# An own opening for the first chunk of an SSM and mixture-of-experts block, and x loaded once

## The edit

Chunk 0 no longer runs stage A as the others do, but its own program `opening`, in which nearly every product has a bank of its own; VectorE makes dt times x there, and the silu of z is moved to the next step. The weights arrive under two semaphores instead of one, and their preparation is ordered by first use. TensorE begins with five products of zeros. The rows of the first 8 scans are fetched ahead of the store of the second half. x of a chunk stays in one of four places, and the residual reads it there; its second load is gone.

```diff
 DRB = 3
+KEEP = 4
 BIG = 3.0e38
+BEFORE = 5
...
-SP_AT = dict(xt=11, store=13, residual=19, spread00=17, spread10=21, spread01=24, spread11=31)
+SP_AT = dict(xt=11, store=13, spread00=17, spread10=21, spread01=24, spread11=31)
...
-        xt = sb("xt", [P, TT, P])
+        xt = sb("xt", [P, KEEP, TT, P])
...
-        def steps(eng, step):
-
-
-            step(0, None, None, None, 0)
+        def steps(eng, opening, step):
+
+
+            opening()
             step(1, 0, None, None, 1)
             step(2, 1, 0, None, 0)
...
-            sp.dma_start(xt[:, :, :], x[0:TOK, :].rearrange("(t p) c -> p t c", p=P)).then_inc(s_x, 16)
-            sp.dma_start(cst[:, :], consts).then_inc(s_w1, 16)
+            sp.dma_start(xt[:, 0, :, :], x[0:TOK, :].rearrange("(t p) c -> p t c", p=P)).then_inc(s_x, 16)
+            sp.dma_start(cst[:, :], consts).then_inc(s_w0, 16)
+            sp.dma_start(win_c[:, :], w_in).then_inc(s_w0, 16)
+            sp.dma_start(cw_b[:, :, :], cw.rearrange("(k c) -> k c", k=TAPS).partition_broadcast(P)).then_inc(s_w0, 16)
             sp.dma_start(chn[:, :], chan).then_inc(s_w1, 16)
-            sp.dma_start(win_c[:, :], w_in).then_inc(s_w1, 16)
-            sp.dma_start(cw_b[:, :, :], cw.rearrange("(k c) -> k c", k=TAPS).partition_broadcast(P)).then_inc(s_w1, 16)
...
-            def load(dst, c, done):
+            def load(c):
+
+                sp.wait_ge(s_xn, TT * c)
+                nonneg(sp, s_x2, c - KEEP + 1)
                 rows_in = x[bass.ds(c * TOK, TOK), :].rearrange("(t p) c -> p t c", p=P)
-                sp.dma_start(dst[:, :, :], rows_in).then_inc(done, 16)
+                sp.dma_start(xt[:, c % KEEP, :, :], rows_in).then_inc(s_x, 16)
...
+            def opening():
+
+                load(1)
+                for w in range(2):
+                    spread_out(0, w, 0, 0)
+                for i in range(AHEAD):
+                    fetch(0, i, 0)
+                for w in range(2):
+                    spread_out(0, w, 1, 0)
...
-                        sp.wait_ge(s_xn, TT * (ca + 1))
-                        load(xt, ca + 1, s_x)
-                    if i == SP_AT["residual"]:
-                        if cc is not None:
-                            if not (isinstance(cc, int) and cc == n_chunks - 1):
-                                sp.wait_ge(s_x2, cc + 1)
-                                load(xres, cc + 1, s_xr)
-                        elif cb is not None:
-                            load(xres, 0, s_xr)
+                        load(ca + 1)
...
+            def opening():
+                pool.wait_ge(s_st, 10)
+                inverse_std(var, neg_m, rstd, shift, s_rs, 0)
...
-            act.wait_ge(s_w1, 16 * SMALL)
-            act.preload_act_table_set("natural_log_exp_and_others")
-            act.activation(pos_a[:, :], alog[:, :], ACT.Exp).then_inc(s_apos, 1)
...
                 act.wait_ge(s_ta, 9 * c + 1 + T + 1)
+                if c == 1 and T == 1:
+                    act.wait_ge(s_dt, 2)
                 act.activation(cv[:, T, :], ps_ab[par][:, :], ACT.Identity,
                                bias=chn[:, C_CB + T:C_CB + T + 1]).then_inc(s_cv, 1)
...
+            def opening():
+
+                act.preload_act_table_set("silu_and_others")
+                act.wait_ge(s_rs, 2)
+                normalize(xt[:, 0, :, :], rstd, shift, xn, s_xn)
+                act.wait_ge(s_ta, 1)
+                act.activation(xnT[:, 0, TAPS - 1:], ps_ab[0][:, :], ACT.Copy).then_inc(s_xnT, 1)
+                act.activation(xnT[:, 1, 0:TAPS - 1], ps_ab[0][:, TOK - TAPS + 1:], ACT.Copy)
+                act.wait_ge(s_w1, 16 * SMALL)
+                for T in range(NT):
+                    act.wait_ge(s_ta, 2 + T)
+                    act.activation(xc[:, 0, T, :], ps_dr[T][:, :], ACT.Silu,
+                                   bias=chn[:, C_CB + T:C_CB + T + 1]).then_inc(s_xc, 1)
+                act.preload_act_table_set("natural_log_exp_and_others")
+                act.activation(pos_a[:, :], alog[:, :], ACT.Exp).then_inc(s_apos, 1)
+                for T, (v, part) in enumerate(((ps_dr[2], soft[:, :]), (ps_c[0], cv[:, 1, :]))):
+                    act.wait_ge(s_ta, 6 + T)
+                    act.activation(part, v[:, :], ACT.Abs).then_inc(s_spa, 1)
+                    act.wait_ge(s_spa, 3 * T + 1)
+                    act.activation(part, part, ACT.Exp, scale=-1.0).then_inc(s_spa, 1)
+                    act.wait_ge(s_spa, 3 * T + 2)
+                    act.activation(part, part, ACT.Ln, bias=1.0).then_inc(s_spa, 1)
+                act.wait_ge(s_ta, 8)
+                act.activation(cmat[:, 0, :], ps_c[1][:, :], ACT.Copy).then_inc(s_c, 1)
+                for T, bank in enumerate((ps_y, ps_ab[1])):
+                    act.wait_ge(s_ta, 5 + 4 * T)
+                    act.activation(sz[:, 0, T, :], bank[:, :], ACT.Copy).then_inc(s_z, 1)
+                for i in range(LOOK - 1):
+                    decays(0, i)
...
                             act.wait_ge(s_ta, 9 * ca + 5)
+                            if ca == 1:
+                                act.wait_ge(s_z, 2)
+                                for T in range(NT):
+                                    act.activation(sz[:, 0, T, :], sz[:, 0, T, :], ACT.Silu).then_inc(s_sz, 1)
                             for T in range(NT):
-                                act.wait_ge(s_cv, 2 * ca + T + 1)
+                                act.wait_ge(s_cv, 2 * (ca - 1) + T + 1)
                                 act.activation(xc[:, par, T, :], cv[:, T, :], ACT.Silu).then_inc(s_xc, 1)
-                            act.wait_ge(s_z, ca + 1)
+                            act.wait_ge(s_z, ca + 2)
                             act.activation(sz[:, par, 0, :], sz[:, par, 0, :], ACT.Silu).then_inc(s_sz, 1)
                             act.activation(sz[:, par, 1, :], ps_ab[par][:, :], ACT.Silu).then_inc(s_sz, 1)
...
-            pe.wait_ge(s_w1, 16 * SMALL)
-            pe.wait_ge(s_wmix, 1)
...
                     nonneg(pe, s_dr, DI * (c - 1))
+                    if c == 1:
+                        pe.wait_ge(s_z, 2)
                     pe.wait_ge(s_xn, TT * (c + 1))
...
+            def opening():
+
+                pe.wait_ge(s_zero, 1)
+                for _ in range(BEFORE):
+                    pe.matmul(ps_y[:, :], prod[:, 0, 0:P], prod[:, 0, :], start=True, stop=True)
+                pe.wait_ge(s_w0, 16 * PROJ)
+                pe.wait_ge(s_xn, TT)
+                for t in range(TT):
+                    mm = pe.transpose(ps_ab[0][:, t * P:(t + 1) * P], xn[:, t, :], ident)
+                mm.then_inc(s_ta, 1)
+                shifted_in = [xnT[:, 0, k:k + TOK] for k in range(TAPS)]
+                xcs = [xc[:, 0, T, :] for T in range(NT)]
+                pe.wait_ge(s_wmix, 1)
+                pe.wait_ge(s_xnT, 1)
+                for T in range(NT):
+                    project([wtap2[:, k, T, :] for k in range(TAPS)], shifted_in, ps_dr[T])
+                pe.wait_ge(s_wmix, 2)
+                pe.wait_ge(s_xc, 2)
+                for T in range(NT):
+                    mm = pe.matmul(ps_ab[0][32 * T:32 * T + 32, :], wdtr[:, T, :], xcs[T], start=True, stop=True)
+                mm.then_inc(s_ta, 1)
+                project([win2[:, 2, :]], [xnT[:, 0, TAPS - 1:]], ps_y)
+                pe.wait_ge(s_dtr, 1)
+                project([wdt2[:, 0, :]], [cv[0:64, 0, :]], ps_dr[2])
+                project([wdt2[:, 1, :]], [cv[0:64, 0, :]], ps_c[0])
+                pe.wait_ge(s_wmix, 3)
+                project([wbc2[:, 0, T, :] for T in range(NT)], xcs, ps_ab[0], s_b)
+                project([wbc2[:, 1, T, :] for T in range(NT)], xcs, ps_c[1])
+                project([win2[:, 3, :]], [xnT[:, 0, TAPS - 1:]], ps_ab[1])
...
-                    dve.wait_ge(s_xr, 16 * (c + 1))
                     dve.tensor_tensor(x2[:, :, :], ps_c[1][:, :].rearrange("p (t d) -> p t d", t=TT),
-                                      xres[:, :, :], ALU.add).then_inc(s_x2, 1)
+                                      xt[:, c % KEEP, :, :], ALU.add).then_inc(s_x2, 1)
                 if j == DVE_AT["cstat0"]:
...
+            def opening():
+
+                dve.wait_ge(s_ta, 4)
+                dve.tensor_scalar(cv[0:64, 0, :], ps_ab[0][0:64, :], cst[0:64, K_ONE:K_ONE + 1], None, ALU.add
+                                  ).then_inc(s_dtr, 1)
+                for T, (v, part) in enumerate(((ps_dr[2], soft[:, :]), (ps_c[0], cv[:, 1, :]))):
+                    dve.wait_ge(s_spa, 3 * T + 3)
+                    dve.scalar_tensor_tensor(out=val[:, 0, T, :], in0=v[:, :], scalar=0.0, in1=part,
+                                             op0=ALU.max, op1=ALU.add).then_inc(s_dt, 1)
+                    dve.wait_ge(s_dt, T + 1)
+                    dve.tensor_tensor(val[:, 1, T, :], val[:, 0, T, :], xc[:, 0, T, :], ALU.mult).then_inc(s_dx, 1)
+                    if T == 0:
+                        dve.wait_ge(s_apos, 1)
```

(81 more changed lines are left out.)

## The computation

```python
x = x + ssm(layernorm(x))          # x: [4, 1024, 128], 8 heads of 16, float32
x = x + moe(layernorm(x))          # 8 experts, hidden 256, best 2 by gate

# ssm, per head: 32 inner channels, 16 states
xin, z = split(xh @ W_in)
xc  = silu(conv_b + sum_j conv_w[:, j] * shift(xin, j))       # 4 taps along the sequence
dtr, Bm, Cm = split(xc @ W_xp)
dt  = softplus(dtr @ W_dt + b_dt)
h   = exp(dt * A) * h + dt * Bm * xc                          # scan over 1024 steps
y   = (sum_n h * Cm + Dp * xc) * silu(z)
out = y @ W_out

# moe
gates = softmax over the best 2 of (x @ Wr + br)
out   = sum_e gates_e * (relu(x @ W1_e + b1_e) @ W2_e + b2_e)
```

## Baseline

| | |
|---|---|
| median of three executions | 675.42 us (674.78 to 676.16) |
| profiled execution, its span | 671.86 us, 670.1 us |
| PE, DVE, ACT, POOL busy | 83%, 79%, 66%, 66% |
| DMA | 152.53 MB, mean 228 GB/s |
| first x normalized (ACT) | 8.96 to 10.6 us |
| first and second convolution product (PE) | 5.10 us from 14.74; 3.70 us from 20.62 |
| dt-rank product (PE), its copy (ACT) | 1.10 us from 30.37; 0.68 us from 31.63 |
| dt product, first half (PE) | 2.07 us from 32.37 |
| Abs, Exp, Ln of it (ACT) | 0.60, 0.63, 0.63 us from 34.47 |
| maximum and sum (DVE) | 0.69 us from 36.42; for the second half, from 41.23 |
| PE clock granted, 15 to 51 us and 51 to 130 us | 0.81, 0.68 of full speed |

### One profiled run, no edit

One profiled execution on the slowest core, in us unless ns is written; L12 is line 12 of the kernel. 1 busy time (PEld: TensorE's weight loads), 2 busy tenths in 40 slices (PEclk: granted clock), 3 DMA queues, 4 the chain that ended last, 5 costly groups with the idle time before them and its releaser, 6 DMA issues.

```text
span 670.1 us, 8681 instructions
## 1 busy us (share of the span) xinstructions
PE 555.0 (83%) x2448; PEld 271.1 (40%) x2448; DVE 531.8 (79%) x883; ACT 441.8 (66%) x870; POOL 443.7 (66%) x404
## 2 busy tenths in 40 slices
PE   1655653299999899999998999899999986799696
PEld 1212110142554355425552555345544543355364
DVE  4018879989999898998998999989989988984300
ACT  2434744367777887788679867787878774475254
POOL 0016658555897789777877888678967895587133
PEclk9966857596999899969999999889998997799699
DMA  7059999998999999999999998999999999890000
GB/s 213 0 145 258 251 271 316 282 229 237 237 274 280 236 285 334 242 220 258 285 271 259 263 341 257 233 230 278 298 249 222 290 284 271 229 241 1 16 1 16
DMA packets 93750, 152.53 MB, mean 228 GB/s; under 512 B 9902, under 2 KB 23366, under 8 KB 93702
## 3 DMA queue, kind: packets, MB, share of 16 engines
q1 hardware_dynamic: 93702, 151.98, 85.9%
HBM read 141.46 MB, written 10.49 MB: 227 GB/s over the span
## 4 chain that ended last, share of the span: by engine, by line
PE 42%; DVE 9%; ACT 8%; issue 3%; POOL 1%; DMA 1%; POOLq 0%; DVEq 0%; ACTq 0%
PE ps_c L675 11%; PE ps_c L656 11%; PE ps_y L598 5%; PE ps_ab L604 5%; DVE state L763 4%; PE ps_dr L656 3%; DVE ps_dr L744 2%; PE ps_ab L675 2%; PE ps_c L670 2%; ACT scaled L513 2%; ACT xn L477 1%; DMA rows<-spread 1%; ACT rows L467 1%; POOL rstdc L430 1%; PE ps_c L688 1%
## 5 line engine op out<-in xcount | busy, mean ns | idle before, releaser
L399 POOL TENSOR_TENSOR prod<-state,cmat 128x512 f32<-128x512 f32 x256 | 322.8, 1274 | 97.3 <-DVE state L763 85.1
L467 ACT ACTIVATE rows<-rows,neg_a 128x512 f32<-128x512 f32 x256 | 175.7, 720 | 38.8 <-DMA rows<-spread 38.5
L744 DVE TENSOR_TENSOR ps_dr<-rows,ps_ab 128x512 f32<-128x512 f32 x256 | 173.5, 678 | 15.3 <-PE ps_ab L604 8.8
L763 DVE TENSOR_TENSOR_SCAN state<-rows,carry,ps_dr 128x512 f32<-128x512 f32 x128 | 162.7, 1272 | 4.4 <-ACT rows L467 4.1
L763 DVE TENSOR_TENSOR_SCAN state<-rows,ps_dr 128x512 f32<-128x512 f32 x128 | 155.0, 1211 | 5.1 <-ACT rows L467 4.9
L656 PE MATMUL ps_c<-xn2T,w 128*128 128x512 f32 x224 | 131.0, 669 | 4.4 <-ACT hid L503 4.4
L675 PEld LDWEIGHTS ps_c<-w,hid 128*128 128x128 f32 x896 | 111.8, 191 | 35.6 <-issue 35.6
L675 PE MATMUL ps_c<-w,hid 128*128 128x128 f32 x896 | 122.6, 281 | 0.0
L503 ACT ACTIVATE hid<-ps_c,b 128x512 f32<-128x512 f32 x112 | 77.3, 690 | 64.8 <-PE ps_c L656 64.1
L442 POOL TENSOR_TENSOR acc<-scaled,acc 128x512 f32<-128x512 f32 x56 | 71.2, 1272 | 19.0 <-ACT scaled L513 17.2
L598 PE MATMUL ps_y<-prod,cst 128*32 128x512 f32 x512 | 77.7, 683 | 6.1 <-POOL prod L399 6.1
(11 more groups left out here) (102 smaller groups left out, 498.1 us busy)
## 6 DMA issues: line engine op xcount, KB each, us to landing
rows<-spread SPq DMA_DIRECT2D x512, 256.0 KB, 6.6
spread<-val SPq DMA_DIRECT2D x32, 256.0 KB, 6.6
xt<-x_in SPq DMA_DIRECT2D x8, 256.0 KB, 4.7
xres<-x_in SPq DMA_DIRECT2D x8, 256.0 KB, 6.3
block_out<-acc SPq DMA_DIRECT2D x8, 256.0 KB, 2.3
w<-w_in SPq DMA_DIRECT2D x1, 1024.0 KB
cw_b<-conv_w_in SPq DMA_DIRECT2D x1, 512.0 KB, 3.8
cst<-consts_in SPq DMA_DIRECT2D x1, 158.0 KB, 2.6
```

The lines of the kernel that those rows point to most:

```text
L399: pool.tensor_tensor(prod[:, n_mod(i), :], state[:, n_mod(i), :], cmat[:, par, :], ALU.mult).then_inc(s_pr, 1)
L467: act.activation(rows[:, 0, i % AHEAD, :], rows[:, 0, i % AHEAD, :], ACT.Exp, scale=neg_a[:, d:d + 1]).then_inc(s_de, 1)
L744: dve.tensor_tensor(ps_dr[i % DRB][:, :], rows[:, 1, i % AHEAD, :], ps_ab[par][:, :], ALU.mult).then_inc(s_dr, 1)
L763: dve.tensor_tensor_scan(state[:, n_mod(i), :], rows[:, 0, i % AHEAD, :], ps_dr[i % DRB][:, :], initial, ALU.mult, ALU.add).then_inc(s_h, 1)
```

## Expected

The prediction took a serial chain to bound the opening and a nearly busy VectorE the rest; the first scan 13.9 us earlier, with load and silus cancelling, gave 661.5 us, range 657 to 667.

## Timing with the edit

Run time went down by 3.2%.

The changed kernel takes 653.80 us (median of four, 650.57 to 657.12) where the kernel before took 675.79 us beside it: a ratio of 0.9675, 95% interval 0.962 to 0.973, 22.0 us less. The forecast was 661.5 us, range 657 to 667; faster, as forecast, but by more than half as much again as the forecast 13.9 us.

What follows compares the result with a forecast made beforehand.

Steps and rivals of the forecast that it cites:

- the forecast 13.9 us: Opening of chunk 0: the first scan begins near 36.8 instead of 50.67 us, 13.9 us earlier.
- the transposes at 8.2 us: Head of the opening: ScalarE normalizes x early, so the x transposes start at 8.2 instead of 12.91 us.
- one serial chain: Before the first scan: no product can begin before its predecessor has left the one PSUM bank; scan at 50.67 us.
- the fetches would no longer stand behind the second half of dt: End of the opening: the first row fetch goes out near 28.5 instead of 42.32 us.
- fetch to scan would stay at 8.35 us: Last stretch before the first scan: 8.35 us from first fetch to scan, as before, so the scan begins near 36.8.
- an earlier start is an earlier end: After the first scan: VectorE is about nine tenths busy, so the start of the scan moves the end with it.
- 5.10 us for the first convolution product: Opening, after the transposes: first convolution product 5.10 us, the second about 3.7, back to back, ending at 18.9.
- 2.07 us for the dt product: Opening, after the dt-rank product: dt product 2.07 us, with later steps putting dt of the first half near 26.3.
- a first scan at 36.8: End of the opening: first fetch near 28.5 plus 8.35 us puts the first scan near 36.8 instead of 50.67.
- the 8.8 of the sum: Opening: both convolution products back to back, 5.10 and about 3.7 us.
- the second load of x gives at most 1 us: Residual's second load, 0.25 MB a chunk of some 19: its removal gives at most 1 us, in chunk 0 alone.
- the two silus moved to the next step: Step after the opening: two extra silus cost at most 1 us, counted against the gain from the removed load.

## Looking back

### Why the prediction had the direction right and the size wrong

**The main cause.** The kernel is faster because its first scan starts 16.5 us earlier, at 34.21 instead of 50.67 us, and what follows the first scan moves with it. With the second load of x put back the changed kernel scans first at 34.21 us and takes 0.9731 of the time of the kernel before. With its first row fetch held back as well, it scans first at 50.22 us and takes 0.9973 (0.9935 to 1.001). So 16.0 us of start are 16.3 us of time, about 3.4 us either way. The whole change brought 22.0 us (ratio 0.9675), and 20.6 us (0.9693) when it was timed again.

**Right: what the opening is made of.** The prediction put the transposes at 8.2 us (8.51 measured), held that the stage before the first scan is one serial chain, that the fetches would no longer stand behind the second half of dt, and that fetch to scan would stay at 8.35 us (8.29 measured). It also held that an earlier start is an earlier end. Two kernels whose first fetch was made to wait bear that out: 16.0 us later cost 16.3 us, and 12.2 to 13.1 us later cost 13.7 us.

**Wrong: TensorE's pace in the opening.** The prediction took 5.10 us for the first convolution product and 2.07 us for the dt product from the kernel before, and put no price on the five products of zeros. It came to a first scan at 36.8; it was 34.21, 2.6 us earlier. With the zeros left out it was 36.75, and the time 2.4 us longer by the ratios (0.9729 against 0.9693, give or take 3.7 us). That 36.75 meets the forecast is partly luck, as two errors nearly cancel: without the zeros both convolution products took 9.19 us, not the 8.8 of the sum, and started 0.3 us later, and the dt product took 1.12, not 2.07. The zeros have TensorE at its faster pace when real work comes: the transposes take 0.63 us instead of 1.09, both convolution products 7.14 instead of 9.19. The Trainium skill, "TensorE: Matmul & The Clock Gate", in "What's actually happening", has "the default state is throttled, and activity releases the throttle". By that rule products of zeros bring the faster pace before the first real work; the run without them agrees (transposes 1.09 us against 0.63). The zeros are not all of it, though: the dt product took 1.12 us with and without them, where it had taken 2.07 before. The windows around the dt products, before and then after, show what differs:

```profile
32.00:42.00 10.00, 4.16 (x5) 1.02 (x5) 1.38 (x2) 4.03 (x7) 1.26 (x1) 0.50 0.14 52
```

```profile
18.00:28.00 10.00, 8.49 (x20) 2.90 (x20) 3.60 (x6) 6.54 (x11) 0.00 (x0) 1.00 0.21 61
```

Before, TensorE waited for ScalarE and VectorE between its products, was busy 4.16 of 10 us and was granted 0.50 (1.2 GHz); in the new order it is busy 8.49 of 10 us and keeps 1.00 (2.4 GHz). The prediction used the duration at the lower level for a stretch that now has the higher one.

**Wrong: nothing gained behind the first scan.** The prediction held that the second load of x gives at most 1 us, in chunk 0 alone, and set that off against the two silus moved to the next step. Even with the measured 16.5 us in place of its 13.9, it would have come to 658.9 us; 5.5 of the 22.0 us lie beyond the start. Taken away alone, the load gave 2.4 us (ratio 0.9964, 0.9936 to 0.9993). Put back into the changed kernel, it cost 2.6 us (0.9731 against 0.9693), give or take 3.7 us. So the load's term was probably too small, but the first interval starts at 0.5 us and the second figure is smaller than its uncertainty. How 0.25 MB a chunk cost this is not shown. The rows took a median of 6.6, 6.9 and 7.4 us to land in the three profiles with the load and 6.0 to 7.0 in the five without. In the profile with the load put back, the stretch from the first scan to the end is 3.5 us longer than in the changed kernel (618.0 against 614.5 us), and 3.4 us of that lie in the last chunk, where TensorE's clock was lower; so the load may act through where TensorE's slow stretches fall, or this is their scatter. The silus were not run by themselves: with start and load as before, they and the rest of the new opening are in the ratio of 0.9973.

**Not settled: the rest.** 16.5 for the start and 2.5 for the load leave some 3 us of the 22.0. With both undone 1.8 us were left (ratio 0.9973, no different from 1 by its interval). One candidate is the start itself: the old opening varies, with a first scan at 50.67 us in the profile of the kernel before and at 54.34 in a kernel with the same opening and no second load, so the kernel before may on the median start later than 50.67. Only one of its executions was profiled, so this stays open. The other candidate is TensorE's clock. Between the two profiles 3.6 us lie in the last chunk: its 32 scans start over 66.0 us at a granted TensorE clock of 0.88 before and over 62.4 us at 0.97 after. A second profile of the changed kernel had 62.4 us at 0.97 too; every variant of either kernel had 65.7 to 66.9 us at 0.88, even those that differ from it only in the opening. So TensorE's clock goes with what the last chunk costs, and whether the change brings the better case or met it twice isn't shown. Over the eight profiles the stretch from the first scan to the end goes, on the whole, with the mean granted clock, from 620.1 us at 0.884 (changed kernel with load and hold) to 612.6 us at 0.917 (with the hold alone). The range of 657 to 667 us took no account of this scatter: executions of the same kernel lie up to 12 us apart (665.31 to 677.18 for the kernel before, at granted clocks of 0.911 and 0.895).

### What to carry to other kernels

In a pipeline that one engine paces, price a change of the opening by when that engine's first paced instruction starts, and check it by holding that instruction back in the new kernel: here 16.0 us of start gave 16.3 us of time. When an opening is rearranged, don't carry over TensorE durations from a stretch with waits; the same product was nearly twice as fast (2.07 and 1.12 us) once the products followed each other. A transfer that nobody waits for may still be worth a third of a per cent when the DMA engines are busy throughout (0.36% here, with an interval from 0.07 to 0.64%), so measure it alone rather than write it off. And profile the kernel before more than once: its opening took 50.67 us in one profile and 54.34 in another with the same instructions.

### What was not expected of the hardware

**The granted clock doesn't show the slow start.** Weight loads of the zero products in the changed kernel, early and late:

```profile
2.50 0.34 PEld L697 LDWEIGHTS ps_y<-prod 128*128 128x128 f32 x1 [0.52 <-issue]
...
7.18 0.19 PEld L697 LDWEIGHTS ps_y<-prod 128*128 128x128 f32 x1 [0.24 <-issue]
...
0.00:15.00 15.00, 12.37 (x26) 5.41 (x27) 7.35 (x36) 4.28 (x8) 1.43 (x6) 1.00 0.82 231
```

The load takes 0.34 us and then 0.19 us, the gap ahead of it 0.52 and then 0.24, yet the clock of the window reads 1.00. The kernel before is alike: its window from 14.7 to 17.5 us reads 1.00, while the weight loads at 15.76 and 16.61 us took 0.34 us, and from 17.96 us on 0.19. Later in the trace the column and the durations agree (0.50 in the window from 32 to 42 us before, where the dt product took 2.07 us). At the start of a trace the pace is to be read from durations.

**GpSimd's additions slow VectorE's small operations.** In the changed kernel whose first fetch waits for 30 additions of 128x512 on GpSimd (about 1.2 us each), the preparation of `wbc` and `wout` on VectorE (SBUF operands alone) took 697 ns each on average, against 276 ns in the changed kernel without the additions, where GpSimd was idle at that time. The average mixes two cases: three of the six took about 0.27 us, the other three 1.12.

```profile
L1083 DVE TENSOR_TENSOR wbc<-chn,cst 128x128 f32<-128x128 f32 x4 | 2.6, 697 | 0.0
L1087 DVE TENSOR_TENSOR wout<-chn,cst 128x128 f32<-128x128 f32 x2 | 1.4, 697 | 0.0
```

```profile
L1063 DVE TENSOR_TENSOR wbc<-chn,cst 128x128 f32<-128x128 f32 x4 | 1.0, 276 | 0.0
...
L1067 DVE TENSOR_TENSOR wout<-chn,cst 128x128 f32<-128x128 f32 x2 | 0.6, 276 | 0.0
```

The Trainium skill, "SBUF — State Buffer", in "SBUF: two separate sides", says that GpSimd and a VectorE operation with two SBUF inputs take a shared port pair in turn, each for a whole instruction; these rows agree. Through the taps of the convolution, which VectorE prepares in the same way, it put off the first convolution product from 9.97 to 13.78 us; the first scan did not depend on that, as the first fetch waited for the additions until 41.77 us.
